# The scale of the softmax exponentials moved from an SBUF column to a ScalarE register, and one pair of maximum products set apart

**Trace summary.** The page is one execution under the profiler, slowest core; times in us unless marked ns, Lnnn a source line. Parts: engine busy times, 40 slices in busy tenths (PEclk is TensorE's granted clock), DMA queues, the critical chain, the costliest instruction groups (busy, mean ns, idle before and its releaser), DMA issues.

```text
span 1799.1 us, 31096 instructions
## 1 busy us (share of the span) xinstructions
PE 1715.8 (95%) x11097; PEld 651.0 (36%) x11098; DVE 1374.8 (76%) x2723; ACT 1423.3 (79%) x1662; POOL 332.5 (18%) x427
## 2 busy tenths in 40 slices
PE   9999999999999999999999999999989999999997
PEld 5432222222222222222222222222217555799996
DVE  7789999999999999999999999999925422355553
ACT  6459999999999999999999999999997411244442
POOL 5534020040000000000000200001010277133332
PEclk9999999999999999999999999999999999999999
DMA  7321021231110111101212011122024723422221
GB/s 234 94 87 49 22 77 33 74 88 36 42 56 22 30 48 36 33 22 33 81 43 76 22 30 32 31 77 61 25 75 175 280 97 118 126 73 63 67 68 42
DMA packets 76510, 124.95 MB, mean 69 GB/s; under 512 B 15652, under 2 KB 49141, under 8 KB 76252
## 3 DMA queue, kind: packets, MB, share of 16 engines
q1 hardware_dynamic: 67628, 99.33, 17.8%
q0 software_dynamic: 7792, 22.57, 3.8%
q10 hardware_dynamic: 960, 1.34, 0.3%
HBM read 76.50 MB, written 47.21 MB: 69 GB/s over the span
## 4 chain that ended last, share of the span: by engine, by line
PE 51%; ACT 26%; DVE 14%; issue 8%; DMA 0%; POOLq 0%; DVEq 0%; POOL 0%; ACTq 0%
ACT prob L1433 24%; DVE mx L1372 12%; PE ps L1305 12%; PE ps L2082 8%; PE ps L1237 8%; PE ps L1618 6%; PE ps L1955 3%; PE ps L780 3%; PE ps L1293 3%; PE ps L2105 3%; PE ps L1648 2%; PE ps L799 1%; ACT step_sb L1414 1%; PE ps L1266 0%; PE ps L622 0%
## 5 line engine op out<-in xcount | busy, mean ns | idle before, releaser
L1433 ACT ACTIVATE prob<-ps,restore 128x1024 f32<-128x1024 f32 x1024 | 1088.1, 1131 | 39.0 <-PE ps L1293 24.2
L1372 DVE TENSOR_REDUCE mx<-ps 128x1 f32<-128x512 f32 x1558 | 1000.1, 684 | 114.5 <-PE ps L1237 109.3
L1305 PE MATMUL ps<-prob,vs 128*32 128x512 f32 x4096 | 545.5, 605 | 7.1 <-ACT prob L1433 6.0
L1237 PE MATMUL ps<-k_high,q_high 48*128 48x512 f16 x1803 | 504.3, 384 | 20.8 <-DVE mx L1372 0.2
L1293 PE MATMUL ps<-q_high,k_high 50*128 50x512 f16 x2048 | 387.1, 382 | 25.6 <-ACT prob L1433 2.3
L1237 PEld LDWEIGHTS ps<-k_high,q_high 48*128 48x128 f16 x1803 | 127.0, 93 | 569.8 <-DVE mx L1372 347.1
L1293 PEld LDWEIGHTS ps<-q_high,k_high 50*128 50x128 f16 x2048 | 98.3, 94 | 243.0 <-ACT prob L1433 236.4
L1369 DVE CUSTOM_DVE_ANT_0 step_sb<-ps,step_sb 128x512 f32<-128x512 f32 x245 | 166.5, 679 | 0.0
L1462 POOL CAST mb<-turned_sb 16x128 f16<-16x128 f32 x32 | 9.0, 280 | 814.1 <-ACT turned_sb L1421 799.2
L1414 ACT ACTIVATE step_sb<-ps 128x512 f32<-128x512 f32 x245 | 147.8, 603 | 0.0
L1305 PEld LDWEIGHTS ps<-prob,vs 128*32 128x32 f32 x4096 | 80.6, 108 | 172.0 <-issue 152.9
(11 more groups left out here) (195 smaller groups left out, 1406.6 us busy)
## 6 DMA issues: line engine op xcount, KB each, us to landing
qk_parts<-parts SPq DMA_DIRECT2D x32, 256.0 KB, 2.4
k_high<-qk_parts SPq DMA_DIRECT2D x63, 128.0 KB, 2.6
head_out<-head_out_sb SPq DMA_DIRECT2D x31, 256.0 KB, 2.9
sorted_in<-zero_row POOLq DMA_DIRECT2D x13, 390.0 KB, 3.9
xs<-sorted_in SPq DMA_DIRECT2D x39, 130.0 KB
xg<-in_x SPq DMA_DIRECT2D x8, 512.0 KB, 5.5
x_rows<-xg SPq DMA_DIRECT2D x8, 512.0 KB, 5.0
n_rows<-n SPq DMA_DIRECT2D x8, 512.0 KB, 3.3
```

The costliest lines, as they stand in the source:

```text
L1237: pe.matmul(ps[:, ring.bank((n, m, u)), :], q_high[p][mine, t * P:(t + 1) * P], keys, start=True, stop=True).then_inc(s_max, 1)
L1305: mm = pe.matmul(ps[32 * j:32 * j + 32, 7, :], vs[buf(h)][:, kt, :], prob[:, (kt + 1) % 2, j * CH:(j + 1) * CH], start=(kt == 0), stop=(kt ...
L1372: dve.tensor_reduce(largest, bank, AX.X, ALU.max).then_inc(s_ring, 1)
L1433: act.activation(prob[:, (kt + 1) % 2, :].rearrange("p (u c n) -> p u c n", u=2, c=2)[:, :, half, :], ps[:, bank:bank + 2, :], ACT.Exp, sc ...
```

**Timings so far.**

| | before |
|---|---|
| median of 3 runs | 1797.73 us |
| lowest and highest | 1796.91 and 1797.86 us |
| the profiled execution, own time | 1800.91 us |
| its span in the trace | 1799.1 us |
| granted TensorE clock | 0.998 |
| busy in the span: PE, ACT, DVE | 1715.8, 1423.3, 1374.8 us |
| busy of 1000 us from 300 to 1300 us: ACT, PE, DVE | 968.21, 952.04, 911.43 us |
| first and last exponential of the attention start at | 128.4 and 1356.2 us |

**Reference program.**

```python
Q = _lora_linear(x, Wq, bq, Aq, Bq).reshape(N, S, HEADS, HEAD_DIM)
K = _lora_linear(x, Wk, bk, Ak, Bk).reshape(N, S, HEADS, HEAD_DIM)
V = _lora_linear(x, Wv, bv, Av, Bv).reshape(N, S, HEADS, HEAD_DIM)
energy = jnp.einsum('nqhd,nkhd->nhqk', Q, K) / jnp.sqrt(jnp.float32(HEAD_DIM))
attn = jax.nn.softmax(energy, axis=-1)
out = jnp.einsum('nhqk,nkhd->nqhd', attn, V).reshape(N, S, EMBED)
```

**Modification.** All exponentials of the attention take their scale from a register of ScalarE, loaded once from the first element of `restore`; before, they took it from the column `restore[:, 0:1]`, one value for each partition, all the same. In the turns with even `kt`, the first score half now stands between the two products of the second pair; before, it stood behind both.

```diff
@@ turn, the branch of even kt
                         weigh(h, kt - 1)
                         if beside:
                             max_half(pe, who, first + 1, 0)
+                        if ahead:
+                            scores(pe, *following, 0)
+                        if beside:
                             max_half(pe, who, first + 1, 1)
                         if ahead:
-                            scores(pe, *following, 0)
                             scores(pe, *following, 1)
@@ attend_scalar
             act.wait_ge(s_range, 7)
+            exponent_scale = nc.alloc_register(act.engine, "exponent_scale")
+            act.reg_load(exponent_scale, restore[0:1, 0:1].bitcast(U32))
...
                     act.activation(prob[:, (kt + 1) % 2, :].rearrange("p (u c n) -> p u c n", u=2, c=2)[:, :, half, :],
-                                   ps[:, bank:bank + 2, :], ACT.Exp, scale=restore[:, 0:1]).then_inc(s_exp_free, 1)
+                                   ps[:, bank:bank + 2, :], ACT.Exp, scale=exponent_scale).then_inc(s_exp_free, 1)
```

**Predicted.** The prediction took attention to be bound by a loop through ScalarE, TensorE and VectorE; 256 periods gaining about 0.18 us each, order and register load nothing, gave 1797.7 - 45, about 1753 us, range 1725 to 1786 us.

**After the run.** Change in run time: -3.0%.

| | before | after |
|---|---|---|
| median | 1797.36 us (4 runs) | 1743.06 us (4 runs, 1743.0 to 1743.89) |
| ratio after / before | | 0.9699, 95% interval 0.9682 to 0.9716 |
| span of the profiled execution | 1799.1 us | 1741.1 us |
| busy of 900 us from 300 to 1200 us: ACT | 871.43 us | 840.34 us |
| the same: PE | 857.02 us | 870.40 us |

The stretch of the exponentials became 53.9 us shorter (1356.2 - 128.4 against 1302.5 - 128.6), and the medians differ by 54.3 us: all of the gain lies in the attention. The spans differ by 58.0 us because the profiled execution of before took 1800.91 us, some 3 us above the median of its kernel, and this lies outside the stretch of the exponentials (571.3 us outside it before, 567.2 us after). The granted clock was 0.998 before and 0.997 after, so it is no part of it.

A forecast was written before the change was run, and what follows sets the result against it.

The forecast's parts named there:

- the register would cost ScalarE as little as having no column: Attention exponentials on ScalarE: 1131 ns with the scale column; a register behaves as no column, like a 1046 ns copy.
- The way out to the other side: Exponentials with a register scale issue later, say 0.03 us net each for 1024, giving 1815 us; slower had chance 0.06.
- a loop of two periods in which four exponentials stand once: Attention loop through ScalarE, TensorE and VectorE: ScalarE sheds about 0.36 us a period, of which a period gains about 0.18 us.
- a period gains 0.18 us in all 256 periods, 45 us: Whole attention: the gain of about 0.18 us a period, over 1024 / 4 = 256 periods, makes about 45 us.
- The shortening of 0.09 us: Each attention exponential on ScalarE gets about 0.09 us shorter once its scale comes from the register.
- VectorE wouldn't stop the gain: Attention period on VectorE: its own seven reads leave about 0.4 us free, so it doesn't stop the gain.
- the order is worth nothing or at most a few microseconds: Even turns on TensorE: score half and pair take the same two slots either way; counted 0 us, at most a few gained.

**Why the prediction was right, and where its sum was off.**

The main cause of the outcome is that the exponential no longer reads its scale from an SBUF column. With the register alone and the old order the kernel took 1745.62 us against 1797.63 us, 52.0 us of the 54.3 us that the whole change won; with the new order alone it took 1796.42 us, which its interval doesn't tell from no change.

That the register would cost ScalarE as little as having no column: right. The prediction took this from a copy of the same shape at 1046 ns, and the exponential came to 1049 ns. With a bias column added to the old kernel the exponential took 1215 ns instead of 1131, so each column costs alike. The Trainium skill, page "ScalarE: Activation LUTs", section "What ACT_TABLE_LOAD costs", has about 93 ns for each `[128,1]` pointer operand. In the kernel where half of the exponentials kept the column, the forms took 1133 and 1040 ns, so this trace agrees; over whole kernels the mean lengths differ by 82 and 84 ns. The way out to the other side, a later issue of an instruction with a register, didn't come: exponentials follow each other at 0.913 us from start to start, where it was 1.005 us.

That only about half of this reaches the end, by a loop of two periods in which four exponentials stand once: right for the plain periods (a period is two key blocks: four score halves, four exponentials, eight products and one step copy, and eight periods make a head). Seven of the eight fell by 0.16 to 0.18 us each (4.69 to 4.51 us is the usual one), where ScalarE shed 0.37 us. The links of the loop, in the trace of the kernel after:

```profile
732.37 1.94 ACT L1437 ACTIVATE prob<-ps 128x1024 f32<-128x1024 f32 x2 [0.28 <-PE ps L1293]
...
734.19 0.61 ACT L1416 ACTIVATE step_sb<-ps 128x512 f32<-128x512 f32 x1
...
734.66 1.96 ACT L1437 ACTIVATE prob<-ps 128x1024 f32<-128x1024 f32 x2
...
736.68 0.10 PEld L1293 LDWEIGHTS ps<-q_high,k_high 50*128 50x128 f16 x2 [0.40 <-ACT prob L1437]
...
738.64 1.29 DVE L1374 TENSOR_REDUCE mx<-ps 128x1 f32<-128x512 f32 x2 [0.16 <-PE ps L1237]
...
739.38 0.10 PEld L1237 LDWEIGHTS ps<-k_high,q_high 48*128 48x128 f16 x2 [0.42 <-DVE mx L1374]
...
740.71 0.60 PE L1293 MATMUL ps<-q_high,k_high 50*128 50x512 f16 x2
...
741.41 1.94 ACT L1437 ACTIVATE prob<-ps 128x1024 f32<-128x1024 f32 x2 [0.28 <-PE ps L1293]
```

An exponential starts at 732.37 when its score half arrives. Four exponentials and the step copy run in one row to 736.62. Their end releases a score half at 736.68; behind it on TensorE follow a product, the weighing and the next product, for which VectorE waits until 738.64; its read releases the next pair at 739.38; behind that pair follow the weighing and the score half of 740.71, for which the exponential of 741.41 waits. That is 9.04 us, two periods, with four exponentials once. Two runs agree. With the register for one score half only, the gain was 27.2 us, about half of 52.0 us, so the saving counts in proportion and no other engine's bound cut it off. With exponentials over half of their columns the period ended at 4.46 us, below the 4.52 us of the register alone, so ScalarE was still part of the loop that set the pace after the change.

That a period gains 0.18 us in all 256 periods, 45 us: this term of the sum was too small. The loop was carried over to every period, but once in each head ScalarE also copies out the head's output. There it had no gap, and its saving counted in full: 4.93 to 4.56 us in the whole change, 0.37 us. With 1.23 us from the seven other periods a head gained 1.60 us, and 32 heads 51 us. The last head gained 1.0 us more than that (31.35 to 28.74 us), because no maximum products run beside it and ScalarE alone sets its pace. The traces have 53.8 us over the 32 heads; the rest, under 2 us, lies mostly in the first heads and the one before the last. The shortening of 0.09 us itself was right: it is 0.092 us from start to start.

That VectorE wouldn't stop the gain: right, but its reserve was put too high. The prediction had about 0.4 us of a period free, from VectorE's own reads alone. With ScalarE out of the way the period came to 4.46 us, so VectorE and TensorE together hold it there, 0.23 us under the 4.69 us of before and 0.06 us under the 4.52 us of the register alone. VectorE's wait for products in a period went from 0.31 us to 0.16 us, and was not used up.

That the order is worth nothing or at most a few microseconds: right. From the products behind the weighing to the first exponential of an even turn's score halves it is 0.71 us with the old order and 0.70 us with the new one (medians over the attention; with the register 0.72 and 0.71 us). In the traces, one of each kernel, the new order alone made the stretch from the first exponential to the last 2.0 us shorter, and on top of the register 2.1 us. In the median times this is 1.2 us, which the interval doesn't tell from nothing, and 2.6 us.

**What to carry to other kernels.**

A scale that is the same for all partitions belongs in a register: where ScalarE is on the path, each column operand of these 128x1024 exponentials cost 0.09 us of it. Price a shorter instruction by the loop it stands in, counting how often it is passed in how many periods, and price apart the periods in which the engine carries extra work and has no gap, because there the whole saving counts. Before shortening it more, take its work away in one run: with exponentials over half of their columns it showed 0.06 us of a plain 4.52 us period left, and 27 us in the kernel as a bound, 7 us of it in the last two heads alone.

**What the runs showed of the hardware that was not expected.**

The length of an instruction in the trace understates what a column costs, by about a tenth. With no column, one and two, the mean length of the exponential was 1049, 1131 and 1215 ns, steps of 82 and 84 ns; from the start of the first exponential of a key block to the start of the second it was 913, 1005 and 1098 ns in the mean, steps of 92 and 93 ns. The overlap of neighbours shrank with each column, from 136 to 126 and 117 ns. So the pace of a row of instructions is to be read from starts, not from lengths.
